# Attention that makes its scores twice, once in rows for the maximum and once in columns for the probabilities

## The diff under test

The scores are made twice. The first time in rows as before, but only for the row maximum; these rows run six heads ahead. The negated maxima of four heads are turned into rows by three small float32 matmuls, split into a high and a low part, and written into eight of the 32 free contraction rows of the stacked queries; the stacked keys carry selector rows (written once by ScalarE, four instructions of 32 partitions x 4 heads x 722) that pick the right one. The second score product, keys as weights and queries moving (six float16 matmuls of 128 keys x 100 queries), thus gives the transposed scores with the maximum already taken off, and ScalarE's exponential (two of 128x300 a head) writes float32 probabilities with keys on the partitions. There is no transpose and no splitting of the probabilities any more, and the values stay one float32 tile. Values and row sums are float32 matmuls of four heads at a time, each head in its own 32-column tile of the array (24 value and 24 sum matmuls of 100 columns for four heads), in four parts placed in the following four heads. The result comes out transposed, is divided by the sums and goes to Wo in four quarters. In layer 0 the attention loop splits 4 units of weights instead of 6; the other two move behind it, and other units go to GpSimd.

```diff
-N_PR, N_PT = 3, 5
+GROUP, AHEAD_S = 4, 6
+N_E = 2 * GROUP
+SHIFT = 64.0
...
-WAY.update({n: "pool" for n in [3, 9]})
-WAY.update({n: "deep" for n in [5, 6, 7, 8, 41]})
+WAY.update({n: "pool" for n in [3]})
+WAY.update({n: "deep" for n in [5, 6, 8, 9, 41]})
...
-IN_ATT0, IN_TAIL, AFTER_TAIL = 4, 10, RING_UNIT[9] + 2
+IN_ATT0, IN_TAIL, AFTER_TAIL = 4, 8, RING_UNIT[9] + 2
...
-TAIL_AT = (4, 4, 3, 3, 2, 2, 0, 6)
-
-ATT0_AT = (0, 0, 1, 2, 2, 1, 2, 2, 1, 2, 2, 2, 2, 2, 1, 1, 1, 0)
+TAIL_AT = (4, 4, 4, 4, 4, 4, 0, 8)
+
+ATT0_AT = (4, 2, 1, 1, 0, 0, 0, 0, 1, 1, 1, 1, 1, 1, 1, 1)
...
-        KT = sb("KT", [P, 2, C, NK], fp16)
-        Kst = sb("Kst", [P, NH, NK], fp16)
-        V = sb("V", [P, KT_TILES, NH, 2, DH], fp16)
+        KT = sb("KT", [P, 2, C, NKP], fp16)
+        Kst = sb("Kst", [P, NH, NKP], fp16)
+        V = sb("V", [P, KT_TILES, NH, DH])
...
-        Pr = [shared[:, k * NKP:(k + 1) * NKP] for k in range(N_PR)]
-        PT_all = shared[:, N_PR * NKP:(N_PR + N_PT) * NKP].bitcast(fp16).rearrange(
-            "p (b s t q) -> p b s t q", b=N_PT, s=2, t=KT_TILES)
-        PT = [PT_all[:, k] for k in range(N_PT)]
+        E = [shared[:, k * KT_TILES * TQ:(k + 1) * KT_TILES * TQ].rearrange("p (t q) -> p t q", t=KT_TILES)
+             for k in range(N_E)]
...
+        def shift_bank(k):
+
+            return psum[3 * DH:3 * DH + 2 * GROUP, 2 + k, 384:384 + TQ]
...
+            nc.gpsimd.memset(KT[:, :, :, NK:NKP].rearrange("p s c n -> p (s c) n"), 0.0).then_inc(pad_set, 1)
             norm_root(0)
-            pool.wait_ge(ctx_lo, C)
-            pads()
+            pool.wait_ge(ln_root, 1)
+            nc.gpsimd.memset(Kst[3 * DH:P, :, NK:NKP], 0.0)
+            nc.gpsimd.memset(Qst[3 * DH:P, :, :], 0.0).then_inc(rows_zero, 1)
+            pool.wait_ge(rows_zero, 1)
             pool_lows(pieces_of(3, 3))
             bias_low()
-            pool_lows(ATT0_PIECES)
+            pool.wait_ge(bias_lo, 1)
+            pool_lows(pieces_of(4, 5))
+            pool_lows(pieces_of(6, 6))
+            pool_lows(pieces_of(7, 7))
+            pool_lows(TAIL_PIECES)
             norm_root(1)
             pool.wait_ge(ffn_used, 2 * NSTEPS)
...
-                    pe.wait_ge(probs[layer], h - 1)
+                    pe.wait_ge(maxed[layer], h - 1)
+                if h > GROUP and h % GROUP == 1:
+                    pe.wait_ge(shifts[layer], h // GROUP)
                 for half in range(2):
                     last = mm(psum[0:TQ, 2 * (h % 2) + half, 0:HALF_K], Qst[0:96, h, :],
                               Kst[0:96, kst_place(h), half * HALF_K:(half + 1) * HALF_K], start=True, stop=True)
                 last.then_inc(scores[layer], 1)
 
-            def probs_transpose(layer, h):
+            def shift_rows(layer, g):
+
+                pe.wait_ge(maxed[layer], GROUP * (g + 1))
+                rows = lowest[0:TQ, g, :, :].rearrange("p a b -> p (a b)")
+                mm(shift_bank(0), rows[:, 0:2 * GROUP], ident[0:TQ, 0:TQ], start=True, stop=False)
+                mm(shift_bank(0), rows[:, GROUP:3 * GROUP], ident[0:TQ, 0:TQ], start=False, stop=True)
+                mm(shift_bank(1), rows[:, 0:2 * GROUP], ident[0:TQ, 0:TQ], start=True, stop=True).then_inc(shift_ps[layer], 1)
+
+            def score_columns(layer, h):
+
                 if h == 0:
-                    pe.wait_ge(pad_set, layer + 1)
-                pe.wait_ge(probs[layer], h + 1)
+                    pe.wait_ge(select_set, 2)
+                    pe.wait_ge(rows_zero, 1)
+                if layer == 0 and h == NH // 2:
+                    pe.wait_ge(select_set, 4)
+                if h % GROUP == 0:
+                    pe.wait_ge(shifts[layer], h // GROUP + 1)
                 for k in range(2):
                     if h > 0:
-                        pe.wait_ge(pt_lo[layer], 2 * h - 1 + k)
+                        pe.wait_ge(probs[layer], 2 * h - 1 + k)
                     for t in range(3):
-                        last = nc.tensor.transpose(psum[:, T_BANK + k, t * TQ:(t + 1) * TQ],
-                                                   Pr[h % N_PR][0:TQ, (3 * k + t) * P:(3 * k + t + 1) * P],
...
+                        last = mm(psum[:, S_BANK + k, t * TQ:(t + 1) * TQ],
+                                  Kst[:, kst_place(h), (3 * k + t) * P:(3 * k + t + 1) * P], Qst[:, h, :], start=True, stop=True)
+                    last.then_inc(scoresT[layer], 1)
+
+            def values(layer, g, part):
+
+                if part == 0:
+                    if g == 0:
+                        pe.wait_ge(v_out[layer], KT_TILES)
+                    if g >= 2:
+                        pe.wait_ge(cols_set[layer], g - 1)
+                    pe.wait_ge(probs[layer], 2 * GROUP * (g + 1))
+                sums = part // 2
+                for t in range(3 * (part % 2), 3 * (part % 2) + 3):
+                    rows = min(P, NK - t * P)
+                    for j in range(GROUP):
+                        h = GROUP * g + j
+                        last = mm(psum[j * DH:(j + 1) * DH, O_BANK + g % 2, sums * TQ:(sums + 1) * TQ],
+                                  onesF[0:rows, :] if sums else V[0:rows, t, h, :], E[h % N_E][0:rows, t, :],
+                                  start=t == 0, stop=t == KT_TILES - 1, tile_position=(0, j * DH))
+                if part == 3:
+                    last.then_inc(pv[layer], 1)
 
             def attend(layer):
-                for s in range(STEPS):
-                    if s < NH:
...
+
+                score(layer, 0)
+                score(layer, 1)
+                vals(layer, EARLY_V0 if layer == 0 else KT_TILES - 1)
+                score(layer, 2)
+                score(layer, 3)
+                if layer == 0:
+                    vals(0, EARLY_V0 + 1)
+                shift_rows(layer, 0)
+                score(layer, 4)
+                if layer == 0:
+                    vals(0, EARLY_V0 + 2)
+                score(layer, 5)
+                for h in range(NH):
+                    score_columns(layer, h)
+                    if h % GROUP == 2 and h + 2 < NH:
+                        shift_rows(layer, h // GROUP + 1)
+                    if h + AHEAD_S < NH:
+                        score(layer, h + AHEAD_S)
+                    if layer == 0 and h == 0:
+                        vals(0, KT_TILES - 1)
+                    if h >= GROUP:
+                        values(layer, h // GROUP - 1, h % GROUP)
+                    if h == NH - 1:
                         output_product(layer, 0)
-                    for h in values_at(layer, s):
-                        values(layer, h)
...
+                        output_product(layer, 1)
+                if layer == 0:
+                    keys(1, 0)
+                for part in range(4):
+                    values(layer, C - 1, part)
+                if layer == 0:
+                    keys(1, 1)
+                output_product(layer, 2)
+
+            def output_product(layer, c):
+                if c == 0:
                     unit_ready(pe, ATT_UNIT[layer][3])
-                    pe.wait_ge(probs[layer], NH)
-                pe.wait_ge(ot_lo[layer], half + 1)
...
+                    pe.wait_ge(maxed[layer], NH)
+                pe.wait_ge(ot_lo[layer], c + 1)
...
+            def out_high(layer, g):
+                act.wait_ge(cols_set[layer], g + 1)
+                nc.scalar.activation(xT[:, g, 0, :], xTf[:, g, :], copy).then_inc(ot_hi[layer], 1)
...
             def probabilities(layer, h):
-                act.wait_ge(maxed[layer], h + 1)
-                if h >= N_PR:
...
+                if h >= N_E:
+                    act.wait_ge(pv[layer], h // GROUP - 1)
                 for k in range(2):
-                    act.wait_ge(probsT[layer], 2 * h + k + 1)
-                    nc.scalar.activation(PT[h % N_PT][:, 0, 3 * k:3 * k + 3, 0:TQ],
-                                         psum[:, T_BANK + k, 0:3 * TQ].rearrange("p (t q) -> p t q", t=3), copy)\
-                        .then_inc(pt_hi[layer], 1)
+                    act.wait_ge(scoresT[layer], 2 * h + k + 1)
+                    nc.scalar.activation(E[h % N_E][:, 3 * k:3 * k + 3, :].rearrange("p t q -> p (t q)"),
+                                         psum[:, S_BANK + k, 0:3 * TQ], ACT.Exp).then_inc(probs[layer], 1)
+
+            def shift_rows_high(layer, g):
+                act.wait_ge(shift_ps[layer], g + 1)
+                if g > 0:
+                    act.wait_ge(shifts[layer], g)
+                nc.scalar.activation(shift_high[3 * DH:3 * DH + 2 * GROUP, :], shift_bank(0), copy, scale=1.0 / SHIFT)\
+                    .then_inc(shift_hi[layer], 1)
+
+            def selectors(k):
+
+                if k == 0:
+                    act.wait_ge(chosen_set, 2)
+                nc.scalar.activation(Kst[3 * DH:P, 8 * (k // 2) + k % 2:8 * (k // 2) + 8:2, 0:NK],
+                                     chosen[3 * DH:P, :].unsqueeze(2).broadcast_to([DH, GROUP, NK]), copy).then_inc(select_set, 1)
 
```

(147 more changed lines are left out.)

204 lines of the change are left out of this document (60 added, 144 removed).

## The program it belongs to

```python
def attention(query, kv, Wq, Wk, Wv, Wo):          # layer 1 adds biases
    q = (query @ Wq.T).reshape(B, Tq, 16, 32)
    k = (kv @ Wk.T).reshape(B, Tk, 16, 32)
    v = (kv @ Wv.T).reshape(B, Tk, 16, 32)
    attn = softmax(einsum('bqhd,bkhd->bhqk', q, k) * 32 ** -0.5, axis=-1)
    out = einsum('bhqk,bkhd->bqhd', attn, v).reshape(B, Tq, 512)
    return out @ Wo.T

x = x + attention0(layernorm(x), ctx)      # Tq = 100, Tk = 722, 512 wide
x = x + experts0(layernorm(x))             # 8 experts, 2 chosen, hidden 1024
x = x + attention1(layernorm(x), ctx)
x = x + experts1(x)                        # 8 experts, 1 chosen, hidden 128
```

## The kernel as it stood

| what | value |
|---|---|
| device time, 3 runs | 281.44 us median (274.8 to 283.43) |
| profiled execution, its time | 276.48 us |
| span of its slowest core | 274.7 us |
| spans of the 8 cores | 268.1 to 274.7 us |
| busy PE / PEld / DVE / ACT / POOL | 85 / 64 / 77 / 70 / 27 % |
| DMA | 53.48 MB, mean 195 GB/s |
| stretch 50 to 85 us (attention, layer 0) | PE 25.80, DVE 28.53, ACT 33.49, POOL 27.02 us busy; clock 0.85 |
| stretch 85 to 108 us (keys of layer 1, first norm) | PE 21.48, DVE 18.52, ACT 11.92 us busy; clock 0.93 |
| stretch 108 to 192 us (experts of layer 0) | PE 75.30, DVE 74.11, ACT 66.61 us busy; clock 0.96; DMA share 0.96 at 308 GB/s |
| stretch 213 to 246 us (attention, layer 1) | PE 27.91, DVE 29.08, ACT 27.90 us busy; clock 0.95 |

### One profiled run, no edit

One profiled execution on the slowest core, in us unless ns is written; L12 is line 12 of the kernel. 1 busy time (PEld: TensorE's weight loads), 2 busy tenths in 40 slices (PEclk: granted clock), 3 DMA queues, 4 the chain that ended last, 5 costly groups with the idle time before them and its releaser, 6 DMA issues.

```text
span 274.7 us, 7064 instructions; the slowest of 8 cores (268.1 to 274.7 us)
## 1 busy us (share of the span) xinstructions
PE 233.7 (85%) x2936; PEld 176.1 (64%) x2936; DVE 212.3 (77%) x383; ACT 192.2 (70%) x388; POOL 75.5 (27%) x92
## 2 busy tenths in 40 slices
PE   6677999868859888898887799999989798788894
PEld 1345645547646555898787779789936486563482
DVE  2559586787784988979999978995979799965631
ACT  2547667989994764798878967973984689872330
POOL 1020074079999300000000000000039999100000
PEclk9799999996895999799999889999999979999999
DMA  6995579965554897997999999899898000000001
GB/s 129 246 358 180 135 230 219 260 217 148 131 140 132 274 307 156 279 328 243 313 320 305 328 340 340 267 339 309 250 289 223 11 0 2 4 0 2 0 2 30
DMA packets 10214, 53.48 MB, mean 195 GB/s; under 512 B 1649, under 2 KB 1777, under 8 KB 4678
## 3 DMA queue, kind: packets, MB, share of 16 engines
q1 hardware_dynamic: 10182, 53.03, 64.4%
HBM read 48.39 MB, written 0.20 MB: 177 GB/s over the span
## 4 chain that ended last, share of the span: by engine, by line
PE 52%; DVE 28%; ACT 8%; issue 5%; DMA 4%; SPq 1%; POOL 1%; POOLq 0%; ACTq 0%
PE psum L538 42%; DVE shared L1143 7%; DVE W L1143 6%; PE psum L660 4%; DMA shared<-in_ctx 4%; DVE negmax L1220 4%; ACT shared L988 2%; ACT shared L978 2%; DVE KT L1143 2%; ACT W L918 2%; DVE tok L1177 1%; PE psum L648 1%; PE psum L672 1%; PE psum L636 1%; DVE bst L1167 1%
## 5 line engine op out<-in xcount | busy, mean ns | idle before, releaser
L918 ACT ACTIVATE W<-stage 128x512 f16<-128x512 f32 x120 | 66.9, 622 | 10.8 <-DMA stage<-in_wk 5.9
L1143 DVE SCALAR_TENSOR_TENSOR W<-stage,W 128x512 f16<-128x512 f32 x100 | 65.5, 719 | 8.1 <-ACT W L918 7.7
L486 POOL TENSOR_TENSOR W<-stage,W 128x512 f16<-128x512 f32 x36 | 43.4, 1213 | 17.8 <-DVE W L1154 15.5
L507 POOL TENSOR_TENSOR rstd<-ve,mhalf 100x1 f32<-100x1 f32 x4 | 2.2, 555 | 146.1 <-DVE ve L1175 127.8
L538 PE MATMUL psum<-ctxH,W 128*128 128x361 f16 x192 | 34.7, 338 | 4.1 <-DVE ctxH L1383 3.7
L660 PE MATMUL psum<-small,shared 100*128 100x100 f32 x192 | 27.0, 284 | 12.8 <-DVE shared L1143 11.3
L538 PE MATMUL psum<-xT,W 128*128 128x100 f16 x720 | 35.4, 208 | 1.9 <-issue 1.0
L538 PEld LDWEIGHTS psum<-xT,W 128*128 128x128 f16 x720 | 34.0, 98 | 2.9 <-issue 2.4
L660 PEld LDWEIGHTS psum<-small,shared 100*128 100x128 f32 x192 | 21.5, 158 | 20.8 <-issue 18.1
L538 PE MATMUL psum<-W,ctxH 128*128 128x512 f16 x144 | 32.9, 379 | 0.0
L1220 DVE TENSOR_REDUCE negmax<-psum 100x1 f32<-100x722 f32 x32 | 28.8, 903 | 5.2 <-PE psum L648 5.1
(11 more groups left out here) (137 smaller groups left out, 320.5 us busy)
## 6 DMA issues: line engine op xcount, KB each, us to landing
stage<-in_w SPq DMA_DIRECT2D x36, 1024.0 KB, 8.4
Kst<-KT SPq DMA_DIRECT2D x48, 90.2 KB, 7.5
stage<-in_wq SPq DMA_DIRECT2D x2, 1024.0 KB, 10.2
stage<-in_wv SPq DMA_DIRECT2D x2, 1024.0 KB, 11.4
stage<-in_wo SPq DMA_DIRECT2D x2, 1024.0 KB, 11.9
shared<-in_ctx SPq DMA_DIRECT2D x4, 361.0 KB, 7.2
stage<-in_wk SPq DMA_DIRECT2D x4, 256.0 KB, 6.7
stage<-in_wk SPq DMA_DIRECT2D x1, 1024.0 KB, 15.1
```

What stands on the lines that cost most here:

```text
L486: nc.gpsimd.tensor_tensor(out[:, 1, :], src, out[:, 0, :], ALU.subtract).then_inc(lo_pool, 1)
L918: nc.scalar.activation(out[:, 0, :], src, copy, scale=W_SCALE)\
L1143: return v.scalar_tensor_tensor(out, src, scale, high, ALU.mult, ALU.subtract)
```

## On the chip

Run time went up by 5.3%.

The changed kernel takes 289.77 us (289.02 to 290.59, 4 runs). The ratio is 1.0529, 95% interval 1.0464 to 1.0594: slower by 5.3%.

What follows compares the result with a forecast made beforehand. It took VectorE to set the pace in layer 1's attention and ScalarE as fullest in layer 0's. From 276 us, 5 less in layer 1, 3 less in layer 0 and 1 more in the experts gave 269 us, range 260 to 281.

Steps and rivals of the forecast that it cites:

- Both gains: Attention of layer 1 5 us shorter (32 us), and layer 0 3 us less, before the experts give 1 us back.
- I count 3 us less there: Layer 0: ScalarE loses about 10 us of copies but gains selectors; postponed splitting fills the next stage; net 3 us less.
- the DMA share of 0.96: Experts: at this share of transfers they give part of the gain back, 1 us.
- the loop was to be relieved on ScalarE: Layer 0 attention: ScalarE loses about 10 us of copies and two units' splitting, gains selectors of about 3 us, two in the loop.
- Start until the first score column: Layer 1 attention: 5.5 us until the first six maxima and the shift are done.
- Four heads without values: Layer 1 attention: four heads at 0.9 us each.
- Twelve heads with a value part: Layer 1 attention: twelve heads at 1.5 us each.
- The rest to the residual add: Layer 1 attention: four value parts behind the loop, 3.6 us, then 1.5 us to the residual add.
- 0.9 us a part was forecast: TensorE, value parts: 2.1 us alone, 0.5 if four column tiles run at once, 0.9 taken because weight loads spoil some.
- the way to the other side: Column tiles don't overlap, a part takes 2.1 us, TensorE bounds either layer's loop: about 295 us; slower by any way 0.21.

## Review

### Why the prediction was wrong

The forecast was 269 us, 260 to 281; measured were 289.8 us, against 275 before. Both gains that it added up came out as losses: 2 us less by the end of the experts of layer 0 (3 less in the attention, 1 more in the experts) became 9.1 us more, and 5 us less in the attention of layer 1 became about 6 more.

- **Main cause: the weight stream in layer 0.** The change takes two of the six units of weights that were split inside the attention loop out of it and splits them behind it, mostly on GpSimd. A unit that isn't split keeps its staging buffer, and there are four. From 60 to 110 us the transfers carried 106 GB/s instead of 190 on the slowest core (medians of the cores: 112 instead of 197), which is 4.2 MB less. The experts that follow need those bytes: they ended 9.1 us later (207.6 against 198.5 us, medians of the cores), of the 14.9 us by which the next attention ended later. With the placement of the weights put back alone the rate was 194 GB/s again on the slowest core (median 186), the experts ended at 201.4 us, and the kernel took 283.2 us, 6.6 less. The end of the experts follows this rate through the other runs too, to within half a microsecond (medians of the cores): 177 GB/s and 200.9 us with the placement put back and the order on VectorE changed, 150 and 203.2 with the two postponed units split by VectorE instead of GpSimd, 135 and 204.7 without the score rows and maxima, 112 and 207.6 in the changed kernel.
- **The step that failed first** is that on layer 0: "I count 3 us less there", with 1 us given back by the experts. It priced the postponed splitting by the engine time that it needs and by the norm that GpSimd delays, and didn't ask what the staging buffers do meanwhile. The prediction had read the DMA share of 0.96 in the experts and charged 1 us for it; a stage that runs at such a share makes up for only part of a stall ahead of it (4.2 MB at the 308 GB/s of that stage before would be about 14 us by estimate, and 9.1 came). That the norm isn't the carrier is shown twice: with the placement put back its root came at 107.0 us (108.1 in the changed kernel) and the experts ended 6.2 us earlier; with the shift of the scores done ahead of a row maximum on VectorE the root came 1.3 us earlier, and the experts ended no earlier.
- **Also in layer 0**, the loop was to be relieved on ScalarE. It was, in work, but two selector instructions of 2.61 us each lie between the exponentials of heads 2, 3 and 4 (about 3 us each had been forecast), and the granted clock was 0.56 from 60 to 70 us and 0.59 from 70 to 80 us. The keys of layer 1, which follow the loop, began at 89.6 us, later than the 85 us of the kernel before; no run took this part by itself.
- **Layer 1: the mechanism in part, the sizes wrong.** 32 us were forecast for its attention and 41.3 came on the slowest core. Start until the first score column: 5.5 forecast, 9.1 measured (2.6 of them a product for the values between the score rows). Four heads without values: 3.6 forecast, 7.5 measured. Twelve heads with a value part: 18 forecast, 18.4 measured, by luck: the first seven took 13.2 us, 1.9 each, and the last five, which make no score rows any more, 5.2 us, 1.0 each, where 1.5 had been set for all. The rest to the residual add: 5.1 forecast, 6.3 measured. What was left out is the order among the engines: VectorE does the row maximum of the head six ahead before the shift that TensorE needs for its next row, so the two wait for each other once a group, and TensorE's granted clock falls after the first of these waits (0.68 of full speed from 231 to 247 us; the two levels are 1.2 and 2.4 GHz). With only these two VectorE operations exchanged this attention took 38.6 us instead of 42.3 (medians of the cores). With filler matmuls at the first waits, and nothing else changed, the clock stayed at 1.00 and it took 38.3 us: with the order as it was, the lower clock carries 4.0 of the 6.1 us lost. The order costs time at an equal clock too: with the exchange the clock over this attention was 0.87 (0.84 without), and the one core that had 0.88 without it took 41.4 us. How the two share what they save was not measured.
- **What was right:** the four column tiles do run at once. A value part of 24 float32 passes took 0.65 us at full clock. One pass of 100 columns that has the array to itself took 87 ns in the transposes before, and 0.17 us for two in the small float32 matmuls that turn the maxima into rows; 24 of them one after another would be 2.1 us by estimate, so the gain is 3.2 times (0.9 us a part was forecast). The Trainium skill, in "TensorE: Matmul & The Clock Gate", Part 3, says that small matmuls in different column groups of the array run concurrently and has 2.38 times for three of them, of 512 columns; this trace agrees, with the 3.2 times estimated here for four, of 100 columns. So the way to the other side that the prediction named, tiles that don't overlap and about 295 us, was not the one that came; that the measured time lies near it is chance.
- **Where the expected gain went.** With the score rows and maxima left out altogether, and no maximum taken off, the kernel took 274.8 us (one run), and from the end of the experts to the residual add of the second attention it took 41.7 us instead of 54.4 (differences of the medians of the cores). The columns, the exponentials and the float32 values are thus cheap; making the scores in rows as well, with the maxima and the waits for them, costs that attention 12.7 us (the shift itself was still made in that run, from zeros). Without it the attention would be 6.9 us shorter than before (48.6 us between the same two points); with it, it is 5.8 us longer.
- **What stays open.** With both repairs (weight placement put back, shift before maximum) the kernel took 280.5 us, the sum of the single gains, and is still about 2% (ratio 1.0212, interval 1.0062 to 1.0363) above the kernel before. By the medians of the cores 2.4 us of that lie ahead of the end of the experts and 1.9 us in the attention of layer 1; they were not taken apart further.

### What to carry to other kernels

Before work is moved out of a stage, ask which buffers it frees there and what will start later for it: two units of splitting moved behind a loop cost over 6 us here, because the transfers behind them stood still and the next stage ran on those transfers. Where two engines feed each other in a loop, put the operation that the other engine waits for first; one exchange of two VectorE operations gave this attention 3.7 us. Price a stage with such waits at a lower clock (0.84 over this attention, 1.00 before), unless something fills them.

### What the runs showed of the hardware

The reciprocal on VectorE of a 128x100 float32 block in PSUM took 0.78 us, nearly as long as a 722-wide row maximum (0.83 to 0.92), and the product of the same size behind it 0.26; a layer has four such pairs where it had two reciprocals of 100x8. And 35 matmuls that compute nothing, placed in TensorE's waits, kept the granted clock at 1.00 and shortened a stage of 42 us by 4.
